# First cross-attention: maxima in a pass of their own, exponentials on turned scores

### What does this kernel compute?

```python
x = x + _L0_xattn_ref(_layernorm(x, axis=-1), ctx_1024, ctx_1024, mask_BxSxS2_ik1, ...)

q = _proj(query, Wq, bq)          # 2 x 16 heads x 256 queries x 16
k = _proj(key, Wk, bk)            # 2 x 16 heads x 4096 keys x 16
v = _proj(value, Wv, bv)
scores = jnp.einsum('bhqd,bhkd->bhqk', q, k) / jnp.sqrt(jnp.float32(D_K))
scores = jnp.where(m == 0, jnp.float32(NEG_INF), scores)
p_attn = jax.nn.softmax(scores, axis=-1)
x = jnp.einsum('bhqk,bhkd->bhqd', p_attn, v)
return jnp.einsum('bsd,ed->bse', x, Wo) + bo
```

### What does the change do?

Each head's scores are computed twice. The first pass (queries on the partitions, pieces of 1024 keys over two PSUM banks) is read once by VectorE for the maximum; nothing of it is kept. VectorE splits the negated maximum of each query into three bf16 parts, TensorE turns them into rows, and ScalarE copies them beside the queries, as rows 96 to 98, against which the keys have rows of ones. The second pass has the keys on the partitions: a matmul of the turned mask with the identity, then two score matmuls of 128 keys x 256 queries on top of it. ScalarE takes the exponential straight out of PSUM, 16 times a head, and the result is what weighing reads. The sums of the exponentials come from a column of ones beside the values. The transposes, their copies and the sums on ScalarE are gone. The mask is loaded in its own and in turned form, in eight pieces of 1 MB over two slots. Key slots are four instead of two, and stand elsewhere.

The diff, cut to its core. From GpSimd's part on, the removed lines are left out: they are those of the functions printed above.

```diff
+OFF = -1.0e30
...
+KEY_SLOTS = 4
+MAX_STEPS = 8
+EXP_STEPS = 16
+MAX_AT = {0: (0,), 2: (1,), 3: (2,), 5: (3,), 6: (4,), 8: (5,), 9: (6,), 11: (7,)}
+OUT_TAKEN_AT = 5
...
+        keyS = RS[:, 0:8192].bitcast(BF16).rearrange("p (u k) -> p u k", u=KEY_SLOTS)
+        qryS = RK[:, 4096:4608].bitcast(BF16).rearrange("p (u k) -> p u k", u=KEY_SLOTS)
+        expS = [PT[:, i, :] for i in range(4)] + [RK[:, 4608 + 512 * i:5120 + 512 * i] for i in range(4)]
+        unread = RX[:, 0:1024].bitcast(BF16).rearrange("p (u k) -> p u k", u=2)
+        identb = QR[:, 0:64].bitcast(BF16)
+        msplit = QR[:, 64:96].bitcast(BF16).rearrange("p (t c) -> p t c", t=QT)
...
+        maskT = RK[:, 0:4096].bitcast(BF16).rearrange("p (k q) -> p k q", q=S)
+        maskw = RS[:, 12288:16384].bitcast(I32).rearrange("p (s k) -> p s k", s=2)
...
             for j in range(DC):
-                pe.matmul(PJ[j][:, 0:S], hselA[:, j, :], recT, start=True, stop=True)
+                for u in range(8):
+                    pe.matmul(PJ[j][:, 0:S], denA[:, u, :], OA[:, 8 * j + u, :], start=(u == 0), stop=(u == 7))
...
-            dve.wait_ge(A.exp_done, (b * H + H) * QT * 4)
-            dve.tensor_reduce(den[:, :, :], dpart[:, :, :].rearrange("p t (h q) -> p t h q", q=4), AX.X, ALU.add)\
-                .then_inc(den_sum, 1)
-            dve.wait_ge(den_sum, b + 1)
-            dve.reciprocal(rden[:, :, :], den[:, :, :]).then_inc(pa_rden, 1)
             for j in range(DC):
+                dve.wait_ge(pa_sum, b * 2 + j + 1)
+                dve.reciprocal(recA[:, j, :], PJ[j][:, 0:S]).then_inc(pa_rec, 1)
+                dve.wait_ge(pa_rec, b * 2 + j + 1)
                 dve.wait_ge(pa_oc, b * 2 + j + 1)
-                dve.tensor_tensor(ON[:, j, :], OC[:, j, :], PJ[j][:, 0:S], ALU.mult).then_inc(pa_on, 1)
+                dve.tensor_tensor(ON[:, j, :], OC[:, j, :], recA[:, j, :], ALU.mult).then_inc(pa_on, 1)
...
-                for t in range(QT):
-                    sp.dma_start(maskw[:, t, :], a["mask"][bass.ds(b, 1), t * P:(t + 1) * P, :]
-                                 .rearrange("b p k -> p (b k)")).then_inc(mask_in, 16)
+                def mask_piece(i):
+                    s_ = i % 2
+                    if i >= 2 or b:
+                        sp.wait_ge(mask_ready, 8 * b + i - 1)
+                    if i < 4:
+                        src = a["mask"][bass.ds(b, 1), i // 2 * P:(i // 2 + 1) * P, i % 2 * 2048:(i % 2 + 1) * 2048]\
+                            .rearrange("b p k -> p (b k)")
+                    else:
+                        src = a["maskT"][bass.ds(b, 1), :, (i - 4) * 2048:(i - 3) * 2048].rearrange("b p k -> p (b k)")
+                    sp.dma_start(maskw[:, s_, :], src).then_inc(mask_in[s_], 16)
+                if b:
+                    sp.wait_ge(pa_x, QT * b)
+                for i in range(2):
+                    mask_piece(i)
                 for e in range(4):
                     sp.wait_ge(kp_d[e], 64 * b + 64 + 16)
                 def head_in(h, u):
...
-                head_in(0, 0)
-                head_in(1, 1)
+                for h in range(3):
+                    head_in(h, h)
...
+                for i in range(2, 8):
+                    mask_piece(i)
+                sp.wait_ge(mask_ready, 8 * b + 8)
+                sp.dma_start(denA, a["denA"]).then_inc(sela_in, 16)
                 sp.wait_ge(pja_out, b * NPJ + RING + NPJ)
                 sp.dma_start(selA, a["selA"]).then_inc(sela_in, 16)
-                sp.dma_start(hselA, a["hselA"]).then_inc(sela_in, 16)
                 sp.dma_start(BOR, a["bo"]).then_inc(sela_in, 16)
-                with sp.Fori(1, H // 2) as p:
-                    for u in range(2):
-                        sp.wait_ge(A.scored, (b * H + 2 * p + u - 1) * A.ns + ONE)
-                        head_in(2 * p + u, u)
+                head_in(3, 3)
...
+            pool.wait_ge(consts, 3)
+            pool.memset(RS[96:128, 0:8192], 0.0).then_inc(keys_one, 1)
+            pool.wait_ge(keys_one, 1)
+            pool.memset(RS[96:99, 0:8192].bitcast(BF16), 1.0).then_inc(keys_one, 1)
+            pool.wait_ge(keys_one, 2)
+            pool.tensor_copy(identb, ident[:, :]).then_inc(consts, 1)
+            pool.memset(QR[:, 64:96], 0.0).then_inc(consts, 1)
...
+                def maxima_rows(h, u):
+                    act.wait_ge(a_turned, b * H + h + 1 + ONE)
+                    act.activation(qryS[96:128, u, :], TURNED[96:128, 0:S], ACT.Copy).then_inc(a_rows, 1)
+                def out_taken(h):
+                    act.wait_ge(a_weighed, (b * H + h + 1) * 4 + 2)
+                    act.activation(OA[:, bass.ds(h, 1), :].rearrange("p a k -> p (a k)"), OT[:, 0:S], ACT.Copy)\
+                        .then_inc(a_out, 1)
+                def exps(h, u, first=False, last=False):
                     g = b * H + h
...
+                    for n in range(EXP_STEPS):
+                        act.wait_ge(a_scored, g * EXP_STEPS + n + 1)
+                        act.wait_ge(a_weighed, g * 4 + n // 4 + 1)
+                        act.activation(expS[n % 8], TP[n % 2], ACT.Exp).then_inc(a_exp, 1)
+                        if n == OUT_TAKEN_AT and not first:
+                            out_taken(h - 1)
+                    if not last:
+                        maxima_rows(h + 1, (u + 1) % KEY_SLOTS)
...
+            pe.sem_inc(a_weighed, 2)
+            pe.sem_inc(a_turned, ONE)
             pe.sem_inc(c_sum, 2)
             pe.sem_inc(tile_turn, 4)
-            pe.wait_ge(consts, 3)
+            pe.wait_ge(consts, 5)
...
+                def maximum_scores(h, u, i):
                     g = b * H + h
...
+                    t, c = divmod(i, 4)
+                    if i == 0:
+                        pe.wait_ge(ks_in[u], (b * (H // KEY_SLOTS) + (h - u) // KEY_SLOTS + 1) * QK_IN)
+                    pe.wait_ge(a_max_taken, g * MAX_STEPS + i + 1)
+                    for k in range(2):
+                        mm = pe.matmul([WIDE0, WIDE1][i % 2][:, k * 512:(k + 1) * 512],
+                                       qryS[0:96, u, t * P:(t + 1) * P],
+                                       keyS[0:96, u, c * 1024 + k * 512:c * 1024 + (k + 1) * 512],
+                                       start=True, stop=True)
+                    mm.then_inc(a_max_mm, 1)
+                def turn_maxima(h):
+                    pe.wait_ge(a_split, (b * H + h + 1) * 3)
+                    for t in range(QT):
+                        mm = pe.matmul(TURNED[96:128, t * P:(t + 1) * P], msplit[:, t, :], identb, start=True, stop=True)
+                    mm.then_inc(a_turned, 1)
+                def exponents(h, u, n):
+                    g = b * H + h
                     if n == 0:
...
+                        pe.wait_ge(a_rows, g + 1)
+                    pe.wait_ge(a_exp, g * EXP_STEPS + n + 1)
+                    pe.matmul(TP[n % 2], identb, maskT[:, 2 * n:2 * n + 2, :].rearrange("p k q -> p (k q)"),
+                              start=True, stop=False, skip_group_check=True)
+                    for k in range(2):
+                        mm = pe.matmul(TP[n % 2][:, k * S:(k + 1) * S],
+                                       keyS[:, u, (2 * n + k) * P:(2 * n + k + 1) * P], qryS[:, u, :],
+                                       start=False, stop=True, skip_group_check=True)
+                    mm.then_inc(a_scored, 1)
+                def weigh(h, v, j):
+                    g = b * H + h
+                    if j == 0:
+                        pe.wait_ge(a_out, g + ONE)
+                        pe.wait_ge(vh_zero, 2 * b + 2)
+                        pe.wait_ge(vh_ready, g + 1)
+                    pe.wait_ge(a_exp, g * EXP_STEPS + 4 * j + 4 + 2)
+                    for k in range(8 * j, 8 * j + 8):
+                        c = k % 4
+                        mm = pe.matmul(OT[32 * c:32 * c + 32, 0:S], VH[:, v, k, :],
+                                       expS[k // 2 % 8][:, k % 2 * S:(k % 2 + 1) * S], start=k < 4, stop=k >= 28,
                                        skip_group_check=True)
...
+                    mm.then_inc(a_weighed, 1)
                 def head(h, u, first=False, last=False):
...
+                    for n in range(EXP_STEPS):
+                        exponents(h, u, n)
+                        if not last:
+                            for i in MAX_AT.get(n, ()):
+                                maximum_scores(h + 1, (u + 1) % KEY_SLOTS, i)
+                        if n == EXP_STEPS - 1 and not last:
+                            turn_maxima(h + 1)
+                        if n == 3 and not first:
+                            weigh(h - 1, (u - 1) % 2, 3)
+                        elif n > 3 and n % 4 == 3:
+                            weigh(h, u % 2, n // 4 - 1)
+                pe.wait_ge(keys_one, 2)
+                for i in range(MAX_STEPS):
+                    maximum_scores(0, 0, i)
+                turn_maxima(0)
...
+                for i in range(8):
```

(158 more changed lines are left out.)

99 lines of the change are left out of this document (29 added, 70 removed).

### Where does the old version spend its time?

The page is one execution under the profiler, slowest core; times in us unless marked ns, Lnnn a source line. Parts: engine busy times, 40 slices in busy tenths (PEclk is TensorE's granted clock), DMA queues, the critical chain, the costliest instruction groups (busy, mean ns, idle before and its releaser), DMA issues.

```text
span 2431.1 us, 51444 instructions
## 1 busy us (share of the span) xinstructions
PE 2166.2 (89%) x16672; PEld 1395.5 (57%) x16672; DVE 1566.6 (64%) x2899; ACT 1472.4 (61%) x2571; POOL 1113.9 (46%) x965
## 2 busy tenths in 40 slices
PE   7899998899998432989999999999999999997889
PEld 3566664566665221466655666656666556665776
DVE  3577772477774898466666667665676666673622
ACT  4488884488885242166666667665676666673411
POOL 3255452444553476036456456454564564564000
PEclk9899999899999755899999999999999999998759
DMA  6311112511110154000000000020000000002000
GB/s 214 128 52 45 47 36 105 182 52 45 48 48 13 68 174 144 35 8 8 0 6 6 6 6 6 5 71 7 8 6 0 6 6 6 6 0 86 1 1 9
DMA packets 51725, 103.56 MB, mean 43 GB/s; under 512 B 5497, under 2 KB 37548, under 8 KB 47404
## 3 DMA queue, kind: packets, MB, share of 16 engines
q1 hardware_dynamic: 51628, 102.33, 12.4%
HBM read 80.03 MB, written 22.28 MB: 42 GB/s over the span
## 4 chain that ended last, share of the span: by engine, by line
PE 76%; DVE 9%; ACT 7%; issue 5%; DMA 2%; POOL 0%; SPq 0%; ACTq 0%; DVEq 0%; POOLq 0%
PE proj_bank L1189 20%; PE out_bank L1271 8%; PE score_bank L1257 8%; PE score_bank L1060 7%; PE turn_bank L1073 5%; PE proj_bank L1073 5%; PE out_bank L1086 4%; PE score_bank L1086 4%; ACT RS L878 3%; ACT RS L915 3%; PE out_bank L1287 1%; DVE RS L341 1%; PE score_bank L1299 1%; DVE RS L1613 1%; PE score_bank L1374 1%
## 5 line engine op out<-in xcount | busy, mean ns | idle before, releaser
L705 POOL TENSOR_TENSOR RV<-RV,RS 128x512 f32<-128x512 f32 x480 | 612.8, 1277 | 60.2 <-ACT RS L878 23.1
L1506 DVE CUSTOM_DVE_ANT_0 RS<-score_bank,RX 128x512 f32<-128x512 f32 x512 | 351.9, 689 | 111.8 <-PE score_bank L1060 104.8
L1744 DVE TENSOR_TENSOR RK<-score_bank,RK 128x512 f32<-128x512 f32 (+1 forms) x400 | 263.8, 659 | 166.3 <-PE turn_bank L1257 81.0
L1767 DVE TENSOR_TENSOR RS<-RS,turn_bank 128x1024 f32<-128x1024 f32 (+1 forms) x288 | 311.6, 1156 | 85.2 <-PE turn_bank L1203 85.2
L915 ACT ACTIVATE RS<-score_bank 128x512 f32<-128x512 f32 (+1 forms) x432 | 247.4, 577 | 156.8 <-DVE RK L1744 122.7
L1257 PE MATMUL score_bank<-QR,RK 64*128 64x256 f32 x1632 | 291.4, 397 | 41.2 <-ACT RS L915 40.7
L778 ACT ACTIVATE RS<-RS,nmax 128x1024 f32<-128x1024 f32 x256 | 292.4, 1142 | 25.1 <-DVE nmax L1511 25.1
L705 POOL TENSOR_TENSOR RV<-RS 128x512 f32<-128x512 f32 x32 | 41.0, 1282 | 551.2 <-ACT RS L878 551.2
L878 ACT ACTIVATE RS<-RS 128x1024 f32<-128x1024 f32 (+1 forms) x288 | 288.9, 1010 | 2.6 <-DVE RS L1767 2.0
L1271 PE MATMUL out_bank<-RS,RV 128*64 128x256 f32 x2176 | 271.9, 389 | 2.5 <-ACT RS L878 2.5
L1257 PEld LDWEIGHTS score_bank<-QR,RK 64*128 64x128 f32 x1632 | 188.5, 186 | 134.1 <-ACT RS L915 89.5
(11 more groups left out here) (266 smaller groups left out, 3434.1 us busy)
## 6 DMA issues: line engine op xcount, KB each, us to landing
key_parts<-RK SPq DMA_DIRECT2D x32, 384.0 KB, 2.6
RK<-key_parts SPq DMA_DIRECT2D x32, 384.0 KB
RX<-ctxT_dram SPq DMA_DIRECT2D x8, 1024.0 KB, 10.1
RS<-mask_dram SPq DMA_DIRECT2D x4, 2048.0 KB, 11.0
RK<-key_parts SPq DMA_DIRECT2D x32, 256.0 KB
RX<-ctx_dram SPq DMA_DIRECT2D x16, 512.0 KB, 3.9
context_normed<-RX SPq DMA_DIRECT2D x16, 512.0 KB, 2.6
RX<-context_normed SPq DMA_DIRECT2D x16, 512.0 KB, 7.4
```

The lines of the kernel that those rows point to most:

```text
L705: pool.tensor_tensor(acc[:, u, :], bank_c(u, 0) if n == 1 else acc[:, u, :], bank_c(u, n), ALU.add)\
L1506: dve.tensor_tensor_reduce(scoreA[:, u, t, n * 512:(n + 1) * 512], SP_[n % 2][:, :], maskb[:, t, n * 512:(n + 1) * 512], 1.0, NEG, ALU.add ...
L1744: ins = dve.tensor_tensor(run_max[:, 0:w], bank, run_max[:, 0:w], ALU.max)
L1767: dve.tensor_tensor(x, x, TP[0][:, S:2 * S].unsqueeze(1).broadcast_to(list(x.shape)), ALU.add)\
```

### What were the times without the change?

| | |
|---|---|
| time, median of 3 runs | 2437.6 us (2436.95 to 2439.29) |
| the profiled execution | 2432.89 us, its span 2431.1 us |
| TensorE busy | 2166.2 us (89%) |
| VectorE, ScalarE, GpSimd busy | 1566.6 us, 1472.4 us, 1113.9 us |
| first cross-attention, first batch: scores begin, attention loop ends | 88 us, 385 us |
| the same in the second batch | 472 us, 767 us |
| read from HBM, written | 80.03 MB, 22.28 MB |

### Faster or slower?

Run time went up by 1.6%.

The changed kernel took 2475.55 us (median of 4 runs, 2474.27 to 2477.15) against 2437.27 us before (4 runs): a ratio of 1.0161, 95% interval 1.0143 to 1.0179, so 1.6% slower. The prediction of 2416 us, range 2378 to 2462, missed on the wrong side. The profiled execution's span is 2472.2 us, 41.1 us more than before.

The account below looks back on a forecast made before the run. TensorE was taken to set the pace in the first cross-attention. A gain of 76 us for two batches less 54 us given back (mask 40, denominators 8, start 6) made -22 us: 2416 us, range 2378 to 2462.

Parts of the forecast that it names:

- TensorE sets the pace in the heads: First cross-attention: TensorE is busy in all of 282.5 us for 16 heads, 17.7 a head; VectorE and ScalarE have time left.
- 14.6 us of matmuls a head: TensorE per head: first pass 3.7 us, mask 3.7, second-pass scores 3.6, weighing 3.6; with 0.9 added, 15.5 us.
- A batch of heads with its first maxima: Cross-attention per batch: first head's maxima 13 us plus the heads, about 260 us against 298, gaining 38, or 76 for two.
- three further pairs: Doubled mask's loads before VectorE starts, in pieces waiting for each other's conversion: 18 to 22 us a batch, 40 us given back.
- The start: Kernel start: TensorE waits for GpSimd's wide fills, some 15 us, about 6 us of it late.
- The denominators: Sums of the exponentials by eight f32 matmuls per half: 4 us a batch, 8 us given back.
- The strongest way to the other side: Weighing doubles, second pass waits on its two banks: head 17.3 us, later start uncovered, about 2465 us; slower had 0.30.
- the likely 0.45: Weighing in eight sets a head with twice the columns: 0.36 to 0.72 us a set, likely 0.45, 3.6 us a head.

### Why was the prediction wrong?

The main cause of the slowdown: the first maxima begin 38 us later in each batch, because the mask pieces are issued and queued behind three heads' key loads, which kept only 0.13 to 0.22 of the DMA engines busy. Two separate edits show it. With one head's loads ahead of the mask instead of three the kernel took 2433.35 us; with the order kept and the same key bytes in transfers of 16 rows it took 2432.67 us; as changed, 2475.55 us. Both together, with a shorter fill at the start, gave 2407.43 us, under the kernel before (ratio 0.9891).

- Right: that TensorE sets the pace in the heads and gains by the change. The forecast of 14.6 us of matmuls a head was measured as 14.6; a head took 15.8 us where 15.5 were forecast, against 17.7 before. A batch of heads with its first maxima took 264 to 265 us instead of 260, and the stretch before was 296 us (13.2 + 282.5 in the rows add up to that), not 298, so the gain was 31.9 + 31.1 = 63 us, not 76.
- The step that failed is the late start, priced by the doubled mask alone: "three further pairs cost an estimated 18 to 22 us a batch, 40 us". The first maxima came 37.9 + 38.8 = 76.7 us late in the two batches. The estimate left out what stood in front of the mask. SyncE needed 27 us to issue three heads' loads (76.87 to 103.95 us); then two pieces of 1 MB took 20.81 us, while later pieces took about 5. In ten of these microseconds the DMA engines were 13% busy at 51 GB/s, as much as two of 16 engines fully busy; with the keys in transfers of 16 rows they were 98% busy at 263 GB/s while the heads and the second mask piece were loaded. The Trainium skill's page "DMA: Bandwidth & Descriptors" (Why a DMA increments its semaphore by 16 and not by 1) says that a transfer runs on the largest number of engines, at most 16, that divides the size of the slowest dimension (above 1) of both of its patterns. By that rule the keys' transfer of three groups of 16 rows onto 48 runs on three engines, the one of two groups on two. The busy share of 0.13 and the run with 16-row transfers agree with it; which engines moved which bytes no view shows.
- The time of the three pairs themselves was guessed nearly right, but not what it adds. With the queue relieved by both edits they took 23.2 us in the first batch, yet the first maxima were only 6 and 9 us later than before. The kernel before had waited 19.70 us at the same place, for a head's query rows, with the DMA engines 0.22 busy at 72 GB/s between 74 and 86 us. This sign that heads' loads are slow, and that the place already held a wait, stood in the profile before; the prediction does not mention it.
- The start: of some 15 us of fills for which TensorE waits, "about 6 us of it late". The start came 13.2 us later. The wait was named rightly and mis-sized: the fills took 6.92 + 13.75 = 20.7 us, GpSimd was ready at 23.13 us, and that alone would have put TensorE 12.4 us later. (The forecast's own row, 0.2 us for 128 columns, would scale to 38 us for these 24576 columns; nothing in it gives 15.) What the prediction lacked was a second hold that ended 0.6 us later still: of VectorE's four operations on x in SBUF one waited until the fill of 16384 bf16 columns was done, so that they took 14.68 us instead of 1.38. Ending TensorE's wait alone therefore gained nothing: with it satisfied early the kernel took 2476.84 us (one run) and TensorE still began at 24.24 us. With the fills behind the normalisation a cast took 13.68 us instead of 0.43, and the time was 2475.78 us; with the fills in a stretch where VectorE's work was not urgent it was 2464.22 us, 11.3 us less.
- The denominators: forecast 4 us a batch, measured 8.4 and 4.3 for everything behind the heads. The two sums by eight f32 matmuls took 3.72 and 3.45 us where the products that they replaced took 0.69 and 0.62 (1.05 and 0.62 in the second batch). The reciprocal, now of 128 x 256 values and in the chain on VectorE, took 1.77 us (0.36 us before, on 128 x 32), so that TensorE is idle for 2.7 us ahead of the output projection instead of 1.3. That projection then took 6.4 and 5.6 us instead of 3.5: it ran at a granted clock of 0.50 for the most part, where the kernel before had 1.00. The second batch looks cheap because the kernel before was slow there: its product of the head outputs took 6.63 us instead of 3.65, at a granted clock of 0.50 to 0.60. These pieces were read from the traces, and no run tries them.
- The strongest way to the other side was also named wrongly. It wanted weighing to double and the two banks to hold up the second pass, a head of 17.3 us. Weighing took 0.50 us a set, near the likely 0.45 and far from 0.72, and a head 15.8. The time came out near that rival's 2465 us for another reason.

In sum: -63 us for the heads, +77 us for the late first maxima, +13 us at the start, +13 us behind the heads: +40 us, and the spans differ by 41.1. The forecast was -76, +40, +6 and +8. So 37 of the 62 us between the two sums are the late first maxima. What stays open is how the last 6 and 9 us before the first reduction divide between the mask's bytes, its ping-pong and the one head that is still ahead.

### What carries over to other kernels?

When a change puts a load behind others on one queue, price what is ahead of it by the time the trace shows for it, not by its bytes. A low DMA busy share with a steady low rate was the sign here, and splitting the transfers or reordering the queue gave 42 to 43 us each without saving a byte. Look also at what the kernel before waits for at the same place, since a new load can hide there. A one-time fill on GpSimd does not become free by lying off TensorE's path; look at which VectorE operations from SBUF to SBUF run meanwhile. When two waits end almost together, removing one of them gains nothing and does not clear the other. And where a rebuilt stage is faster inside, measure separately how late it begins.

### What did the runs show that was not expected?

- One VectorE normalisation, cast or conversion between SBUF tiles waited for nearly all of a wide GpSimd memset: four operations took 14.68 us instead of 1.38, a cast 13.68 us instead of 0.43, a conversion 14.39 us instead of 1.21; with a fill of 6.92 us the four took 7.41 us. VectorE's statistics of x, also read from SBUF, kept their 1.41 us beside the first fill. These wide memsets cost 0.84 ns a column whatever the width of their elements and the number of partitions: 6.92 us for 8192 f32 columns on 32 and on 3 partitions, 13.75 us for 16384 bf16 columns on 3.
- Nine transfers a head, six of them for the keys with 16 rows each, were faster than six with the same bytes, three of them for the keys with 48, 32 and 16 rows: 43 us of 2476.
- Weighing with 32-column groups side by side took 0.50 us a set (four products) at 256 columns and about 0.36 us at 128: not in proportion to the columns.
